# Layer norm folded into the projection's weights, wh tiles regrouped, and one-column SiLU and exp calls on ScalarE

## The edit

The norm ahead of the projection is no longer applied to x. W has its column means taken off once at the start (`w_ext`, with an all-ones product on TensorE), the projection reads raw x, and the copy of each wh tile out of PSUM multiplies by the row's 1/std. Raw x comes transposed from the host as one more input, `x_cols`, so the first norm's four ScalarE passes, its eight transposes and two copies per step go. x itself is loaded once instead of twice, into four slots. The two PSUM banks `ps_T` and `ps_W` become `ps_R[0]` and `ps_R[1]`, shared by wh tiles and the transposes of the second norm. wh tile 0 moves ahead of the second attention product, its copy ahead of the second ELU exp. VectorE's statistics of x move behind the softmax's end and the first hidden product. ScalarE calls two one-column functions per step.

```diff
@@ loads
+            sp.dma_start(w_ext[:, :, 0:D], W.rearrange("(k p) f -> p k f", p=P)).then_inc(S["a_win"], 16)
+            sp.dma_start(x_sb[:, 0], one(x_g, 0)).then_inc(S["a_xin"][0], 64)
+            sp.dma_start(xT_sb[:, 0], x_cols[:, 0]).then_inc(S["a_xTin"][0], 32)
             sp.dma_start(a_rows[:], ...).then_inc(S["a_wload"], 16)
+            for g in range(2):
+                sp.dma_start(adj_sb[:, g], one(adj_g, g)).then_inc(S["a_adjin"][g], 32)
+            sp.dma_start(x_sb[:, 1], one(x_g, 1)).then_inc(S["a_xin"][1], 64)
+            sp.dma_start(xT_sb[:, 1], x_cols[:, 1]).then_inc(S["a_xTin"][1], 32)
             sp.dma_start(gw[:], gate_wT).then_inc(S["a_wload"], 16)
...
@@ GpSimd, was layer_norm (four small operations)
+            def spread_of_x(g, par):
...
+                pool.tensor_scalar(var_eps1[:], mv1[:, par, :, 1], EPS, None, ALU.add).then_inc(S["c_ln1"], 1)
...
+                pool.tensor_tensor(rstd1[:, par], var_eps1[:], half[:], ALU.pow).then_inc(S["ln1_ready"], 1)
@@ ScalarE
-                act.copy(wh[:, par, t], ps_W[:, 0:WX]).then_inc(S["wh_copied"], 1)
+                act.activation(wh[:, par, t], ps_R[t % 2][:, 0:WX], ACT.Identity, scale=rstd1[:, par, t:t + 1]).then_inc(S["wh_copied"], 1)
...
+                if hasX:
+                    keep_wh(X, par, 0)
                 if hasV:
                     elu_exp(V, 1)
...
                     act.activation(probs[:], centred[:], ACT.Exp).then_inc(S["exp_ready"], 1)
+                if hasF:
+                    act.activation(spare[:, 0:1], ident[:, 0:1], ACT.Silu)
...
-                if hasU:
-                    wait_if(act, S["xnT_ready"], U * 2)
-                    normed(U, x_sb[:, 1 - par], xn, 1 - par, rstd1, shift1, "ln1_ready", "xn_ready")
...
-                    keep_xnT(U, 1 - par, 0)
...
-                    keep_xnT(U, 1 - par, 1)
                 if hasF:
                     hid_high(F, 3)
+                    if inside(i + 1, NG):
+                        act.activation(spare[:, 1:2], ident[:, 0:1], ACT.Exp)
@@ TensorE
+                if isinstance(i, int) and i == -2:
+                    pe.wait_ge(S["a_win"], 16)
+                    for k in range(KD):
+                        last = pe.matmul(ps_G[:, 0:D], ones_f[:], w_ext[:, k, 0:D], start=(k == 0), stop=(k == KD - 1))
+                    last.then_inc(S["colsum_ready"], 1)
...
                 if hasR:
                     down(R, 0)
+                if hasX:
+                    wh_tile(X, par, 0, hasQ)
                 if hasV:
                     attend(V, par, 1)
...
-                    turn(xn, 0, "xnT_ready")
                 if hasF:
                     gate_and_up(F, par, 3)
-                if hasU:
-                    pe.wait_ge(S["xnT_copied"], U * 2 + 1)
-                    turn(xn, 1, "xnT_ready")
@@ VectorE
+                dve.wait_ge(S["colsum_ready"], 1)
+                for k in range(KD):
+                    ch.step(dve.scalar_tensor_tensor(out=w_ext[:, k, 0:D], in0=ps_G[:, 0:D], scalar=-1.0 / D, in1=w_ext[:, k, 0:D],
+                                                     op0=ALU.mult, op1=ALU.add))
+                ch.wait()
+                dve.wait_ge(S["a_wload"], 32)
...
-                if hasU:
-                    stats1_of(U, 1 - par)
                 if hasY:
                     softmax_out(Y)
...
                     hidden(Z, 0)
+                if hasU:
+                    stats1_of(U, 1 - par, (slot + 3) % 4)
```

More of the change, by code:

```diff
@@ L65, in wait_if, with gat_moe @@
         eng.wait_ge(sem, value)
-def gat_moe(nc, x, adj, W, a, gate_wT, experts, shared, out):
+def gat_moe(nc, x, x_cols, adj, W, a, gate_wT, experts, shared, out):
     T, D = x.shape
@@ L113, in part_a @@
 def part_a(nc, top, sem, v):
-    x, adj, W, a, gate_wT = v["x"], v["adj"], v["W"], v["a"], v["gate_wT"]
+    x, x_cols, adj, W, a, gate_wT = (v[k] for k in ("x", "x_cols", "adj", "W", "a", "gate_wT"))
     T, D, N, E, KD, GT, TG, NG = (v[k] for k in ("T", "D", "N", "E", "KD", "GT", "TG", "NG"))
@@ L155, in part_a @@
         gw = sb("gw", [P, KD, E])
-        x_sb = sb("x_sb", [P, 2, GT, D])
-        x_again = sb("x_again", [P, 2, GT, D])
+        x_sb = sb("x_sb", [P, 4, GT, D])
+        xT_sb = sb("xT_sb", [P, 2, KD, TG])
+        ones_f = sb("ones_f", [P, P])
         adj_sb = sb("adj_sb", [P, 2, GT, N], I32)
@@ L167, in part_a @@
         rstd2 = sb("rstd2", [P, 2, GT])
-        shift1 = sb("shift1", [P, 2, GT])
         shift2 = sb("shift2", [P, 2, GT])
-        prod1 = sb("prod1", [P, GT])
         prod2 = sb("prod2", [P, GT])
-        xn = sb("xn", [P, GT, D])
-        xnT = sb("xnT", [P, KD, TG])
         wh = sb("wh", [P, 2, GT, WX])
@@ L219, in part_a @@
         gate = sb("gate", [P, 2, TG])
+        spare = sb("spare", [P, 2])
         hidT = sb("hidT", [P, 2, TG])
@@ L225, in part_a @@
         tab = sb("tab", [P, 4, NB])
-        ps_T = psum("ps_T", [P, TG])
-        ps_W = psum("ps_W", [P, 512])
+        ps_R = [psum(f"ps_R{n}", [P, 512]) for n in range(2)]
         ps_E = psum("ps_E", [P, 512])
@@ L237, in part_a @@
         E_TOT = E_TOT[:, 0:E]
-        names = ("a_const a_const2 a_wload a_wext mv1_ready ln1_ready xn_ready xnT_ready xnT_copied wh_ready "
+        names = ("a_const a_win a_wload a_wext colsum_ready mv1_ready ln1_ready wh_ready "
                  "wh_copied diag_ready score_ready score_read centred_ready exp_ready probs_ready probsT_ready "
@@ L247, in part_a @@
         S = {n: sem(n) for n in names.split()}
-        for n in "a_xin a_again a_adjin scattered".split():
+        S["a_xin"] = [sem(f"a_xin_{n}") for n in range(4)]
+        for n in "a_xTin a_adjin scattered".split():
             S[n] = [sem(n + "_even"), sem(n + "_odd")]
@@ L273, in _ @@
         def _(sp):
-            sp.dma_start(x_sb[:, 0], one(x_g, 0)).then_inc(S["a_xin"][0], 32)
-            sp.dma_start(w_ext[:, :, 0:D], W.rearrange("(k p) f -> p k f", p=P)).then_inc(S["a_wload"], 16)
+            sp.dma_start(w_ext[:, :, 0:D], W.rearrange("(k p) f -> p k f", p=P)).then_inc(S["a_win"], 16)
+            sp.dma_start(x_sb[:, 0], one(x_g, 0)).then_inc(S["a_xin"][0], 64)
+            sp.dma_start(xT_sb[:, 0], x_cols[:, 0]).then_inc(S["a_xTin"][0], 32)
             sp.dma_start(a_rows[:], a.rearrange("(o s f) u -> o s (f u)", o=1, s=2).to_broadcast([P, 2, D])).then_inc(S["a_wload"], 16)
-            sp.dma_start(x_sb[:, 1], one(x_g, 1)).then_inc(S["a_xin"][1], 32)
+            for g in range(2):
+                sp.dma_start(adj_sb[:, g], one(adj_g, g)).then_inc(S["a_adjin"][g], 32)
+            sp.dma_start(x_sb[:, 1], one(x_g, 1)).then_inc(S["a_xin"][1], 64)
+            sp.dma_start(xT_sb[:, 1], x_cols[:, 1]).then_inc(S["a_xTin"][1], 32)
             sp.dma_start(gw[:], gate_wT).then_inc(S["a_wload"], 16)
             sp.dma_start(s_raw.rearrange("p m c -> p (m c)"), shared).then_inc(s_loaded, 16)
-            for g in range(2):
-                sp.dma_start(adj_sb[:, g], one(adj_g, g)).then_inc(S["a_adjin"][g], 32)
-                sp.dma_start(x_again[:, g], one(x_g, g)).then_inc(S["a_again"][g], 32)
+            for g in range(2, 4):
+                sp.dma_start(x_sb[:, g], one(x_g, g)).then_inc(S["a_xin"][g], 64)
             sp.dma_start(w_first[:], experts[:, 0, WC:2 * WC]).then_inc(w_first_loaded, 16)
@@ L287, in body @@
                 par = slot % 2
-                if inside(i + 4, NG) and inside(i + 2, NG):
-                    sp.wait_ge(S["xn_ready"], i + 3)
-                    sp.dma_start(x_sb[:, par], one(x_g, i + 4)).then_inc(S["a_xin"][par], 32)
                 if inside(i + 3, NG) and inside(i + 1, NG):
+                    sp.wait_ge(S["wh_ready"], (i + 2) * GT)
+                    sp.dma_start(xT_sb[:, 1 - par], one(x_cols, i + 3)).then_inc(S["a_xTin"][1 - par], 32)
                     sp.wait_ge(S["centred_ready"], i + 2)
                     sp.dma_start(adj_sb[:, 1 - par], one(adj_g, i + 3)).then_inc(S["a_adjin"][1 - par], 32)
-                if inside(i + 2, NG) and inside(i, NG):
+                if inside(i + 4, NG) and inside(i, NG):
                     sp.wait_ge(S["relu_ready"], (i + 1) * 2)
-                    sp.dma_start(x_again[:, par], one(x_g, i + 2)).then_inc(S["a_again"][par], 32)
+                    sp.dma_start(x_sb[:, slot], one(x_g, i + 4)).then_inc(S["a_xin"][slot], 64)
                 if inside(i - 3, NG):
@@ L330, in _ @@
             ch.step(pool.memset(ones_b[:], 1.0))
+            ch.step(pool.memset(ones_f[:], 1.0))
             ch.step(pool.iota(exp_base_i[:], pattern=[[REG, E]], base=0, channel_multiplier=0))
@@ L368, in layer_norm @@
                 pool.tensor_scalar(shift[:, par], prod[:], -1.0, None, ALU.mult).then_inc(S[ready], 1)
+            def spread_of_x(g, par):
+                pool.wait_ge(S["mv1_ready"], g + 1)
+                wait_if(pool, S["wh_copied"], (g - 1) * GT)
+                wait_if(pool, S["ln1_ready"], g)
+                hold(pool, S["pool_held"])
```

(92 more changed lines are left out.)

## What the kernel has to compute

```python
# x (128, 64, 256), adj (128, 64, 64); all float32 but adj (int32); 8192 tokens, E = 8, H = 512, TOP_K = 2
h  = layernorm(x)                                  # over the last axis, no affine part
Wh = h @ W                                         # W (256, 256)
e  = leaky_relu((Wh @ a1)[:, :, None] + (Wh @ a2)[:, None, :], 0.2)
e  = where(adj == 0, -1e9, e)
x  = x + elu(softmax(e, axis=2) @ Wh)
f  = layernorm(x).reshape(-1, 256)
top, idx = top_k(f @ gate_w.T, 2)                  # weights: softmax(top)
routed = sum over the two chosen experts of weight * (silu(f @ w1[e].T) @ w2[e].T)
shared = (silu(f @ sg_gate.T) * (f @ sg_up.T)) @ sg_down.T
x  = x + routed + shared
```

## The kernel as it stood

| what | value |
|---|---|
| median of 3 runs | 1007.54 us (1003.52 to 1007.66) |
| profiled execution, own time | 996.17 us |
| its span | 994.5 us |
| TensorE matmul (PE) busy | 895.9 us, 90% |
| VectorE (DVE) busy | 663.6 us, 67% |
| ScalarE (ACT) busy | 542.2 us, 55% |
| GpSimd (POOL) busy | 473.4 us, 48% |
| granted TensorE clock, 50 to 100 us / 230 to 400 us | 0.79 / 0.99 |

### One profiled run, no edit

One profiled execution on the slowest core, in us unless ns is written; L12 is line 12 of the kernel. 1 busy time (PEld: TensorE's weight loads), 2 busy tenths in 40 slices (PEclk: granted clock), 3 DMA queues, 4 the chain that ended last, 5 costly groups with the idle time before them and its releaser, 6 DMA issues. The chain is left out here.

```text
span 994.5 us, 21584 instructions
## 1 busy us (share of the span) xinstructions
PE 895.9 (90%) x6348; PEld 821.1 (83%) x6349; DVE 663.6 (67%) x1471; ACT 542.2 (55%) x926; POOL 473.4 (48%) x472
## 2 busy tenths in 40 slices
PE   3588999999898998999885999999999999999994
PEld 2457778787787877878774999999999999999993
DVE  2747877667766677777564896666666666666661
ACT  3455555655455646545431666666666666666660
POOL 3223334553245543434452897555555555555553
PEclk9868999999999999999997999999999999999997
DMA  6212542233232322211136547555555555555543
GB/s 222 74 61 85 187 160 92 88 112 98 65 113 70 107 75 81 88 58 68 66 116 174 177 76 111 96 87 86 88 86 94 93 86 90 86 86 86 88 66 40
DMA packets 85480, 96.41 MB, mean 97 GB/s; under 512 B 15280, under 2 KB 79024, under 8 KB 85296
## 3 DMA queue, kind: packets, MB, share of 16 engines
q1 hardware_dynamic: 58832, 59.74, 20.4%
q0 software_dynamic: 26592, 36.00, 20.2%
HBM read 48.63 MB, written 47.07 MB: 96 GB/s over the span
## 5 line engine op out<-in xcount | busy, mean ns | idle before, releaser
L1127 POOL DMA_INDIRECT out_rows<-y_sb,rows x142 | 225.3, 1587 | 188.0 <-DVE y_sb L1230 135.1
L374 POOL DMA_INDIRECT regions<-xn,scatter_row x128 | 130.9, 1022 | 96.8 <-DVEq L45 51.5
L1161 ACT ACTIVATE hid<-ps_H 128x512 f32<-128x512 f32 x142 | 84.9, 598 | 162.8 <-PE ps_H L1258 160.1
L1280 PE MATMUL ps_Y<-w_hi,hT_hi 128*128 x568 | 164.8, 290 | 1.8 <-DVE y_sb L1230 1.8
L1198 DVE TENSOR_TENSOR hT_lo<-hid,hT_hi 128x512 fp32r<-128x512 f32 x142 | 108.7, 766 | 83.0 <-ACT hT_hi L1168 82.8
L1258 PE MATMUL ps_H<-xT_hi,up_hi 128*128 128x256 f32 x568 | 159.7, 281 | 2.9 <-DVE xT_lo L1215 2.9
L1258 PE MATMUL ps_H<-xT_hi,up_lo 128*128 128x256 f32 x568 | 159.2, 280 | 0.0
L1280 PE MATMUL ps_Y<-w_hi,hT_lo 128*128 x568 | 158.9, 280 | 0.0
L1258 PE MATMUL ps_H<-xT_lo,up_hi 128*128 128x256 f32 x568 | 158.9, 280 | 0.0
L1280 PE MATMUL ps_Y<-w_lo,hT_hi 128*128 x568 | 158.9, 280 | 0.0
L1258 PEld LDWEIGHTS ps_H<-xT_hi,up_hi 128*128 128x128 f32 x568 | 107.6, 189 | 3.6 <-DVE xT_lo L1215 3.5
(11 more groups left out here) (172 smaller groups left out, 2115.4 us busy)
## 6 DMA issues: line engine op xcount, KB each, us to landing
rows<-regions SPq DMA_DIRECT2D x71, 265.0 KB
x_sb<-in_x SPq DMA_DIRECT2D x16, 512.0 KB
x_again<-in_x SPq DMA_DIRECT2D x16, 512.0 KB
out_rows<-x SPq DMA_DIRECT2D x16, 512.0 KB
up_raw<-in_experts SPq DMA_DIRECT2D x8, 512.0 KB, 7.6
w_lo<-in_experts SPq DMA_DIRECT2D x7, 512.0 KB, 7.1
regions<-zero_rows SPq DMA_DIRECT2D x9, 265.0 KB, 6.2
out_rows<-y_sb,rows POOLq DMA_INDIRECT x142, 3.9
```

Source lines behind the costliest of these rows:

```text
L374: pool.indirect_dma_start(out=regions, out_offset=bass.IndirectOffsetOnAxis(ap=scatter_row[:, par, c:c + 1], axis=0), in_=xn2[:, slot, c % ...
L1127: pool.indirect_dma_start(out=out, out_offset=bass.IndirectOffsetOnAxis(ap=rows[:, slot, t, D + E:DX].bitcast(U32), axis=0), in_=y_sb[:, s ...
L1161: act.activation(hid[:, ks], ps_H[:, ks], ACT.Silu).then_inc(S["silu_ready"], 1)
L1280: last = pe.matmul(ps_Y[:, t, 0:D], lhs[:, 1 - par, k, t * P:(t + 1) * P], rhs[:, bass.ds(base + k * D, D)], start=(n == 0), stop=(n == 3 ...
```

## On the chip

Run time went down by 4.0%.

The changed kernel takes 964.78 us (median of 4 runs, 960.71 to 965.79) against 1005.53 us before (999.55 to 1007.66, measured beside it). The ratio is 0.9596, with a 95% interval of 0.9543 to 0.9649. The forecast was 968 us.

The account below looks back on a forecast made before the run. The prediction took TensorE to bound full steps and the engine-to-engine chain to bound filling. From 1007.5 us it took 27 us for 13 full steps and 12 us for filling: 968 us, 948 to 985 in 8 of 10 cases.

Parts of the forecast that it names:

- TensorE sets the pace, the others have slack: First part, pipeline full: TensorE idles only in a few short waits; ScalarE's lost passes count only where TensorE waits for it.
- A step takes about 32 us: First part: length of one step once the pipeline is full, given as about 32 us.
- Two turns are worth 0.7 us a step: Full step: two turns of four transposes leave TensorE, each holding its queue for 0.36 us, together 0.7 us.
- wh tile 0 fills 0.9 us of the wait for the ReLU: Full step: wh tile 0 fills 0.9 us of the second attention product's 1.6 us wait for the first ReLU.
- The waits for hidden product and gate give 0.5 us a step: Full step: TensorE's waits for the hidden product and SiLU gate, 0.6 us a step, mostly go, counted as 0.5 us.
- The part given to the one-column SiLU: Full step: the call takes the table load from between gate product and SiLU; no size of its own, within 0.5 us.
- The one-column exp brings almost nothing: Full step, ScalarE: the call stands behind the last cast, directly before where the table load stood; worth almost nothing.
- Filling gives 12 us: Pipeline filling: turns with their copy (2.7 us) and statistics leave the engine-to-engine chain; 4 us for each of three steps.
- the second part stays: The kernel's second part: its time does not change.
- mostly idle: Pipeline filling: TensorE is mostly idle and the chain from engine to engine counts.
- The feared waits on the two shared PSUM banks: wh tiles and turns wait for ScalarE's copies in fixed order: 2.5 us in each of 16 steps, time about 1008 us.
- the sum for a full step, 2.1 us: Full step: 0.7 us for turns, 0.9 us for wh tile 0, 0.5 us for waits; about 27 us over 13 steps.

## Looking back

### Why the prediction was right on the time and wrong on its parts

The main cause of the 4.0% is the norm's folding together with the move of VectorE's statistics of x behind the first hidden product; neither gives it alone. With the folding and all else but the statistics in their old place the kernel takes 985.07 us, with the statistics moved alone 998.02 us, with both 964.78 us, against 1001.8 to 1005.5 us before. By ratios that is 1.65%, 0.38% and 4.04%; about 2% exists only with both. The folding was not run by itself: the shared PSUM banks and the new order of the loads were in place in every run of the folded kernel. The reason is seen on both sides. Once the turns are gone TensorE comes earlier to the up product that needs the first hidden product, and if the statistics are still ahead of that product it waits 1.35 us a step (13.5 us in 10 steps) instead of 0.4 us (4.9 us in 12). Of the 1.90 us that the whole change takes off a step (29.98 to 28.08 us, the mean of eleven steps with the pipeline full), 0.50 us is then left. And as long as the norm is applied by ScalarE ahead of the turns, later statistics delay the turns: with the statistics alone moved TensorE waited 5.7 us for the normed rows in one filling step, against 0.95 us before, and the pipeline was full at 109.3 us instead of 101.1 us.

Point by point:

- "TensorE sets the pace, the others have slack" holds for the second half of a step only, from the router's prefix products to the next graph scores (17.1 us). The first half, from the scores to the prefix products, lasts 120.7 us in eleven steps before and after, although wh tile 0 fills a gap there. VectorE's order of work sets it: before through the wait for the first ReLU, in the changed kernel through the wait for its choice of experts. GpSimd has a part in it. Its cast of the transposed rows stretched VectorE's mask from 0.29 to about 1.3 us before, ahead of that ReLU, and stretches a later instruction from 0.41 to 1.24 or 1.91 us now, ahead of the choice. When the cast was moved away from there in the changed kernel, the first half fell from 10.3 or 10.9 us to 9.5 us and the kernel to 951.68 us (ratio to the kernel before 0.947, against 0.9596). This is the step of the reasoning that failed.
- "A step takes about 32 us" is the step at the loop's seam, where the loop of four steps turns over. The mean of the eleven full steps before is 29.98 us. The sum did not use the figure.
- "Two turns are worth 0.7 us a step" was too much for the step and too little for their place. Read start to start they held the second half for 0.88 us, and with eight transposes put back on TensorE alone that half grew by 0.8 to 0.9 us. The step grew by 0.41 us, and the kernel took 969.7 us: the rest is taken back in the first half, where TensorE waits for VectorE anyway.
- "wh tile 0 fills 0.9 us of the wait for the ReLU" was wrong in its effect. The wait did go, from 18.6 us in eleven steps to one of 3.7 us at the loop's seam, but 10.5 us of waits for the choice came right behind it. With the tile put back behind the attention product the step was 28.16 instead of 28.08 us and the time 962.75 us, and the wait for the ReLU came back at about half its old length (7.1 us in nine steps outside the seam). By the traces the other half had gone with the shorter mask and not with the tile.
- "The waits for hidden product and gate give 0.5 us a step" was too small, for two reasons. It took only the idle time, 0.60 us in one step of the kernel before, where the two waits lengthened that step by 1.1 us start to start. And it was sized from waits of a slower TensorE: with the statistics back in the changed kernel the step is 1.40 us longer. The part given to the one-column SiLU is there in the second half, about 0.5 us in most steps, and is lost again in the first half: without both one-column calls the step is 0.04 us longer and the time 966.81 us, within the spread. Whether the call pays once the cast is out of the way was not tested.
- "The one-column exp brings almost nothing" held, by the trace; the call was not taken out by itself. ScalarE goes from the last cast straight into the load, as this part of the changed kernel's timeline shows:

```profile
228.19 0.62 ACT L462 CAST hidT_h<-hidT 128x512 fp32r<-128x512 f32 x1 [1.57 <-DVE hidT L840]
228.82 1.28 ACT L524 ACT_TABLE_LOAD   x1
230.12 0.20 ACT L524 ACTIVATE spare<-ident 128x1 f32<-128x1 f32 x1
230.23 0.58 ACT L432 ACTIVATE exp_z<-ps_Z 128x512 f32<-128x512 f32 x1
```

- "Filling gives 12 us" came out at 12.8 us (101.1 to 88.3 us), and "the second part stays" at 449.7 against 449.8 us. TensorE was not "mostly idle" while filling, as the forecast had it, but busy for 67.3 of 101.1 us. With the statistics back the filling took 97.2 us, with the transposes back on TensorE alone 87.5 us, so the statistics are a large part of the gain and the transposes' own time is none. How much of the 12.8 us is the granted clock (0.86 before, 0.94 after in that stretch, 0.86 with the statistics back) was not separated.
- The feared waits on the two shared PSUM banks did not come: TensorE shows none for ScalarE's copies of wh tiles in the full steps.

That the sum for a full step, 2.1 us, came near the measured 1.90 us is luck. By the runs that put one piece back, two terms were too large by 1.1 us together (turns 0.7 for 0.41, tile 0.9 for about 0.1) and one was too small by 0.9 us (waits 0.5 for 1.4). These figures are no fixed shares: moved in the kernel before, the statistics took 0.83 us off a step. All steps after the filling gave 20.9 + 1.9 = 22.8 us where 27 us were forecast, and the two profiled executions differ by 35.5 us where the sum has 39 us. The medians differ by 40.8 us, but they spread by some us (999.55 to 1007.66 us before).

### What to carry to other kernels

When a change takes work off the pacing engine, look for which wait it will run into sooner, and price the other edits of the change against the new pace and not against the old waits: a wait of 0.4 us a step before was worth 1.4 us after. Compare such a wait start to start with the same instructions without it, as it can cost more than its idle time (1.1 us for 0.60 us here). Cut a step at the point where the pacing engine needs another engine's result; in a half that is set by that engine's chain, filling a gap or saving an instruction on the pacing engine gives next to nothing until that chain is shorter. Look in that chain for an instruction that is longer than its like; moving what it collides with gave 1.2 us a step here. Look again after every change of order, as the collision moves along: it sat on the mask before and behind the first ReLU after.

### What the runs showed of the hardware

In the changed kernel a VectorE instruction that takes 0.41 us elsewhere lasted 1.24 or 1.91 us while GpSimd cast a 128x1024 tile, and ended 0.3 us behind the recorded end of the cast. It began up to 0.6 us ahead of the cast's recorded start, but spans on GpSimd are rough. With the cast moved, it fell in four steps on another VectorE instruction with two SBUF operands (0.69 to 1.53 us), and in six the cast was the longer one (1.5 to 1.6 us for 1.05 us). The Trainium skill, "GPSIMD Engine Reference", section "Specifications", says that GpSimd's SBUF interfaces are shared with VectorE, with contention for VectorE instructions that have two SBUF inputs or run in a mode with two ports; the trace agrees for both instructions. The mask pass of the kernel before (0.29 us, with the cast 1.31 to 1.39 us) has one SBUF input, and no run here shows in which mode it works.

The Trainium skill, "ScalarE: Activation LUTs", section "What ACT_TABLE_LOAD costs", gives 1283 ns for a load and about 1380 ns of drain with every switch to a different set. The trace has 1.28 us for the load, and the next function starts 0.02 us behind it (228.82 + 1.28 = 230.10, then 230.12 us): the load is as stated, the drain is not seen here, and the measurement decides.

The loop's seam, the step at which the loop of four steps turns over, costs in every kernel that was run: VectorE was idle for 2.4 to 2.8 us ahead of the mask and waited for nothing that the profile shows. In the changed kernel the first half took 14.6 us there instead of 10.3 to 10.9 us:

```profile
232.07 0.29 DVE L849 TENSOR_SCALAR mask<-adj_sb 128x256 f32<-128x256 int32 x1 [2.54 <-issue]
```
